# Making the second product of six more experts in rows of slots, and loading two gates earlier, in a mixture-of-experts block

## The chip, the cores and the metric

The kernel runs on one core of one Trainium2 chip. The core has five engines, each with a queue of its own: PE (TensorE, matrix products into PSUM banks), DVE (VectorE, elementwise work), ACT (ScalarE, activations and copies), POOL (GpSimd) and SP (SyncE, which here only issues DMAs). The metric is the device time of one execution in microseconds (us).

## What is computed

The block takes x (4 x 256 x 256, thus 1024 tokens of 256 numbers). A layer norm and a product with a quantized context come first, gated by a tanh; then a second layer norm and a mixture of experts, gated by another tanh. The mixture, cut to what matters:

```
logits = xt @ gate_w ; top_p, top_i = top 2 of softmax(logits)
for k in 0, 1:                       # each expert has 160 slots for each k: 320 in all
    buf[e, slot] = xt[token]         # tokens beyond an expert's 160 slots are dropped
    h = gelu(buf @ w1 + b1)          # 256 -> 1024
    y = h @ w2 + b2                  # 1024 -> 256   (the "second product")
    y = y + gelu(buf @ wd) @ wu      # low rank, 32
    out[token] += y[e, slot] * top_p
out += 0.2 * (the same block with shared weights, for all tokens)
x = x + tanh(g_ffn) * out
```

## The kernel before, in words

All products of the mixture are made from two float32 parts each (a rounded one and the rest, "hi" and "lo"), so that `products()` issues three matmuls for one tile (lines 742 to 744). Splitting weights into the parts is work of ACT (hi) and DVE (lo).

The work goes in units `u`. Units 0 to 2 and 11 are quarters of the tokens for the shared block; units 3 to 10 are the experts 0 to 7 (`NQ0` is 3, `LAST` is 10). For each unit PE makes `up(u)` (the first product, 8 tiles of the 1024 hidden numbers and one low-rank tile, each of 6 matmuls) and later `down(u)` (the second product). The order on PE is written out by hand: in the loop, unit u's second product is followed by the first product of unit u + 2. Each engine walks its own list in order and waits on semaphores.

The second product has two forms. In `down` an expert's result is made turned: the weights `w2` stand in the array and the 320 slots stream through, 2 halves of the 256 outputs x 8 hidden tiles x 3 products, with one low-rank matmul for each half. ACT then adds b2 (`expert_out`, which writes `yt`), PE turns the result back into rows of slots with six transposes (`expert_rows` on PE, line 954, in the middle of `up(u + 2)`), and DVE scales each row by its token's weight and writes `y_sb` (`expert_rows` on DVE). Experts 0 to 5 go this way. In `down_chunk` the hidden numbers stand in the array and the 256 outputs of `w2` stream through, once for each chunk of slots (128, 128 and 64): the result is in rows at once, b2 comes in through two extra rows of the low-rank matmul (`wu_st`, whose extra rows DVE fills in `split_wu`, line 1242), and DVE scales it in `chunk_rows`. Experts 6 and 7 go this way; `in_chunks(u)` says which.

POOL adds the rows of `y_sb` to the tokens' rows in memory with indirect DMAs (`add_rows`). It also gathers the tokens of later experts. PE turns gathered tokens for expert u + 2 with `dispatch(e, 0)` ahead of unit u's second product and `dispatch(e, 1)` inside it. Both use one PSUM bank, so the second half waits until DVE has taken the low part of the first (`dispatch_lo`, line 1282, behind all of DVE's `split_hidden`, lines 1252 to 1261, of the unit before).

At the start SP issues the loads: four quarters of x, two gates (one number each, spread over 128 partitions), the shared w1, sixteen small tensors, w2. ACT issues the context's four loads from its own queue. ACT's list then centres and scales x (`centre`, `scale_x`), waits for the gates, makes their tanh, loads the gelu table, and scales the context (`scale_ctx`); DVE makes the statistics, the scales and the rounding constants (`load_stats`, `round_x`, `round_ctx`).

Of the kernel before, what the change touches and what calls it, by code (L numbers as in the profile page):

```python
# [16 lines left out]
def flamingo_moe_block(nc, x, ctx_2048, g_xattn, g_ffn, gate_w, w1, b1, w2, b2, wd, wu,  # L17
# [5 lines left out]
    ALU = mybir.AluOpType  # L23
# [3 lines left out]
    P = 128  # L27
# [45 lines left out]
    with stack:  # L73
        def sb(name, shape, dt=f32):
            return stack.enter_context(nc.sbuf_tensor(name, shape, dt))
# [117 lines left out]
        hs = sb("hs", [LR + 2, 2, EC], f32r)  # L193
        yt = sb("yt", [P, KD, EC])

# [86 lines left out]
        def in_chunks(u):  # L282

            return LAST - 1 <= u <= LAST

# [4 lines left out]
        def downs(u):  # L290

            return sum(CH if in_chunks(v) else KD for v in range(u))
# [31 lines left out]
        def _(sp):  # L324
            for b in range(B):
                sp.dma_start(x_sb[:, TB * b:TB * (b + 1), :], xt_d[:, TB * b:TB * (b + 1), :]).then_inc(x_in[b], 16)  # L326
            sp.dma_start(gates[:, 0:1], g_xattn.rearrange(flat, a=1).broadcast_to([P, 1])).then_inc(gates_in, 16)
            sp.dma_start(gates[:, 1:2], g_ffn.rearrange(flat, a=1).broadcast_to([P, 1])).then_inc(gates_in, 16)
            sp.dma_start(w1_raw[:, :, :], sw1_d).then_inc(w1_in, 16)
            small = [  # L330
                (gw_raw[:, :, :], gate_w.rearrange("(k p) e -> p k e", p=P)),
                (wu_raw[LR:LR + 1, E, :], sb2.rearrange(flat, a=1)),
                (wu_raw[LR + 1:LR + 2, E, :], sb2.rearrange(flat, a=1)),
                (wu_raw[LR:LR + 1, E - 2:E, :], b2[E - 2:E, :].unsqueeze(0)),
                (wu_raw[LR + 1:LR + 2, E - 2:E, :], b2[E - 2:E, :].unsqueeze(0)),
                (bias_raw[0:E * FT, :], b1.rearrange("e (f p) -> (e f) p", p=P)),
# [58 lines left out]
        def _(act):  # L395
# [82 lines left out]

            def expert_out(u, d):

                act.wait_ge(down_ps, downs(u) + d + 1)
                c = E * FT + (u - NQ0) * KD + d
                act.activation(yt[:, d, :], ACC[d][:, 0:EC], ACT.Identity, bias=bias_t[:, c:c + 1]).then_inc(acc_free, 1)

            def centre(b):
# [48 lines left out]
            centre(0)  # L534
            scale_x(0)
            centre(1)
            act.wait_ge(gates_in, 32)
            act.activation(tanh_g[:, :], gates[:, :], ACT.Tanh).then_inc(tanh_done, 1)
            act.activation(warm[:, :], gates[:, :], ACT.Gelu)
            scale_ctx(0)  # L540
            centre(2)
# [50 lines left out]
            for u in range(2, UNITS - 2):  # L592
                e = u + 2 - NQ0
                if e < E:
                    dispatch_hi(e, 0)
                if u == LAST - 1:
                    break
                if new_set(u + 2):
                    split_w1(u + 2)
                if new_set(u + 1):  # L600
                    split_w2(u + 1, 0)
                if e < E:
                    dispatch_hi(e, 1)
                if not by_rows(u):
                    expert_out(u, 0)
                if new_set(u + 1):
                    split_w2(u + 1, 1)
                if not by_rows(u):
                    expert_out(u, 1)
                gelus(u + 2)  # L610
# [8 lines left out]
            for t in range(TB):  # L619
                i = NT - TB + t  # L620
                act.wait_ge(acc_free, KD * (LAST - 1) + t + 1)
                act.dma_start(out_d[i], x_sb[:, i, :]).then_inc(stored, 16)
# [116 lines left out]
        def _(pe):  # L739
# [162 lines left out]
            def down_chunk(u, c):  # L902
# [5 lines left out]
                dst = (*ACC, ROWS_A)[c][0:n, 0:D]  # L908
                if u == LAST:
                    pe.wait_ge(y_banks, CH * (E - 2) + c + 1)  # L910
                elif c < KD:
                    pe.wait_ge(acc_free, KD * (u - 1) + c + 1)
                else:
                    pe.wait_ge(y_banks, CH * (E - 2))
                for f in range(FT):
# [11 lines left out]
            def dispatch(e, g):  # L927
# [13 lines left out]
                last.then_inc(xg_ps, 1)  # L941

            def expert_rows(u):

                e = u - NQ0
                pe.wait_ge(acc_free, KD * (u + 1))
                if e:
                    pe.wait_ge(y_banks, CH * e)
                for bank, chunks in ((ROWS_A, (0, 1)), (ROWS_B, (2,))):
                    for c in chunks:  # L950
                        n = rows_of(c)
                        for d in range(KD):
                            spot = (c % 2) * D + d * P
                            last = pe.transpose(bank[0:n, spot:spot + P], yt[:, d, c * P:c * P + n], ident_f[:, :])  # L954
                    last.then_inc(y_ps, 1)

# [92 lines left out]
            for u in range(2, LAST - 1):  # L1049
                e = u + 2 - NQ0  # L1050
                if e < E:
                    dispatch(e, 0)
                down(u, 0, between={FT - 1: lambda: dispatch(e, 1)} if e < E else {})
                down(u, 1)
                up(u + 2, between={} if is_shared(u) else
                   {4: lambda: expert_rows(u), 6: slot_weights} if u == NQ0 else
                   {2 if u == LAST - 2 else 4: lambda: expert_rows(u)})
            for c in range(CH):
# [9 lines left out]
        def _(dve):  # L1068
# [217 lines left out]

            def expert_rows(u):
                e = u - NQ0
                if e >= 2:
                    dve.wait_ge(added[e - 2], 16 * CH)  # L1290
                for c in range(CH):
                    n, col = rows_of(c), e * CH + c
                    bank = ROWS_B if c == 2 else ROWS_A
                    if c != 1:
                        dve.wait_ge(y_ps, 2 * e + (2 if c == 2 else 1))
                    dve.tensor_scalar(y_sb[0:n, e % 2, c, :], bank[0:n, (c % 2) * D:(c % 2 + 1) * D], slot_w[0:n, col:col + 1],  # L1296
                                      None, ALU.mult).then_inc(y_banks, 1)

            def chunk_rows(u, c):

                e = u - NQ0
                if c == 0:
                    dve.wait_ge(added[e - 2], 16 * CH)
                n, col = rows_of(c), e * CH + c
                dve.wait_ge(down_ps, downs(u) + c + 1)
                dve.tensor_scalar(y_sb[0:n, e % 2, c, :], (*ACC, ROWS_A)[c][0:n, 0:D], slot_w[0:n, col:col + 1],
                                  None, ALU.mult).then_inc(y_banks, 1)
# [159 lines left out]
            for u in range(2, UNITS - 2):  # L1467
# [11 lines left out]
                if new_set(u + 1):  # L1479
                    for c in range(2):  # L1480
                        split_w2(u + 1, c)
                    split_wu(u + 1)
                if u == NQ0 + 1:
                    weights_of_slots()
                    expert_rows(NQ0)
                if is_shared(u):
                    shared_out(u)
                for p in range(PAIRS):
                    split_hidden(u + 2, p)
                    if p == (0 if u == LAST - 2 else 2) and u > NQ0:  # L1490
                        expert_rows(u)

# [47 lines left out]
```

## Time and profile before

| | |
|---|---|
| median of 3 runs | 234.91 us (234.84 to 234.96) |
| the profiled execution | 234.97 us |
| its span in the profile | 233.2 us |
| PE busy | 217.1 us (93%), 1642 matmuls |
| weight loads on PE | 207.8 us (89%) |
| DVE busy | 183.8 us (79%) |
| ACT busy | 146.7 us (63%) |
| POOL busy | 98.1 us (42%) |
| mean granted clock of PE | 0.985 |

Busy shares are means over the whole span. Matmuls overlap, and a matmul is shown from its start until its result is out, so the distance between two starts is what one costs in a full queue.

### The profile page before, as it was taken

What the parts mean: (1) busy time and instruction counts of PE and PEld (TensorE: products, weight loads), DVE (VectorE), ACT (ScalarE), POOL (GpSimd) and SP (SyncE); (2) the same over time, 40 slices, a digit from 0 to 9 for tenths busy, and PEclk for the clock granted to TensorE, in tenths of its full rate; (3) what the DMA queues carried; (4) which work ended last, traced back from release to release, by engine and by line L of the source; (5) the groups of instructions that cost most, each with busy time, mean ns of one, the idle gap of its engine ahead of it and who ended that gap; (6) DMA issues with size and microseconds to landing.
All of it is one profiled execution on the core that took longest, in us unless ns stands there. A gap on an engine that the chain in (4) does not pass through costs nothing.

```text
span 233.2 us, 4413 instructions
## 1 busy us (share of the span) xinstructions
PE 217.1 (93%) x1642; PEld 207.8 (89%) x1642; DVE 183.8 (79%) x385; ACT 146.7 (63%) x297; POOL 98.1 (42%) x94
## 2 busy tenths in 40 slices
PE   4665968999998999999999999999999999999995
PEld 2454866999998999999999999999999999999995
DVE  2989998998969489779969996895895896993541
ACT  2599979852576585667457584675665865813460
POOL 3350602300058997223000888587360452546600
PEclk9997699999999999999999999999999999999999
DMA  7799101149322602921731947848557349665551
GB/s 215 249 232 238 49 0 45 48 157 318 113 79 75 233 3 74 353 93 56 238 124 41 352 82 184 290 48 216 213 59 256 108 55 306 110 179 60 55 184 45
DMA packets 26124, 34.02 MB, mean 146 GB/s; under 512 B 4492, under 2 KB 22854, under 8 KB 26056
## 3 DMA queue, kind: packets, MB, share of 16 engines
q1 hardware_dynamic: 20760, 27.20, 36.3%
q0 software_dynamic: 3968, 5.25, 13.7%
q10 hardware_dynamic: 1376, 1.31, 1.7%
q8 instruction: 13, 0.21, 0.4%
q14 instruction: 7, 0.06, 0.1%
HBM read 28.77 MB, written 6.55 MB: 151 GB/s over the span
## 4 chain that ended last, share of the span: by engine, by line
PE 75%; DVE 14%; DMA 3%; ACT 3%; issue 2%; SPq 1%; POOL 0%; DVEq 0%; ACTq 0%
PE ps L742 23%; PE ps L743 22%; PE ps L744 22%; DMA gates<-in_g_ffn_dram 3%; PE ps L939 2%; PE ps L954 2%; DVE w_lo L1218 2%; PE ps L899 1%; DVE power L1137 1%; DVE cq_t L1344 1%; DVE x_sb L1186 1%; ACT xg L524 1%; DVE x_max L1145 1%; SPq L326 1%; PE ps L814 1%
## 5 line engine op out<-in xcount | busy, mean ns | idle before, releaser
L460 ACT ACTIVATE gl<-ps,bias_t 128x320 f32<-128x320 f32 (+1 forms) x96 | 48.6, 511 | 47.1 <-PE ps L744 46.8
L717 POOL DMA_INDIRECT acc_rows<-y_sb,tok_idx x24 | 43.6, 1817 | 56.3 <-DVE y_sb L1296 42.0
L1254 DVE TENSOR_TENSOR h_lo<-gl,h_hi 128x640 fp32r<-128x640 f32 (+1 forms) x48 | 37.3, 780 | 6.9 <-ACT h_hi L445 5.7
L704 POOL DMA_INDIRECT xg<-x_rows,tok_idx x24 | 27.6, 1152 | 33.9 <-DVE tok_idx L1354 19.4
L742 PE MATMUL ps<-xgt_hi,w_hi 128*128 128x320 f32 x128 | 40.3, 315 | 0.7 <-DVE xgt_lo L1282 0.7
L743 PE MATMUL ps<-xgt_lo,w_hi 128*128 128x320 f32 x128 | 39.6, 309 | 0.0
L744 PE MATMUL ps<-xgt_hi,w_lo 128*128 128x320 f32 x128 | 39.6, 309 | 0.0
L1252 DVE CAST h_hi<-gl 128x640 fp32r<-128x640 f32 x32 | 16.4, 511 | 17.1 <-ACT gl L460 16.9
L1218 DVE TENSOR_TENSOR w_lo<-w_raw,w_hi 128x1024 fp32r<-128x1024 f32 x20 | 23.6, 1218 | 3.5 <-ACT w_hi L405 3.5
L742 PEld LDWEIGHTS ps<-xgt_hi,w_hi 128*128 128x128 f32 x128 | 24.1, 188 | 0.9 <-DVE xgt_lo L1282 0.9
L743 PEld LDWEIGHTS ps<-xgt_lo,w_hi 128*128 128x128 f32 x128 | 24.1, 188 | 0.0
L744 PEld LDWEIGHTS ps<-xgt_hi,w_lo 128*128 128x128 f32 x128 | 24.1, 188 | 0.0
L405 ACT ACTIVATE w_hi<-w_raw 128x1024 fp32r<-128x1024 f32 x20 | 20.2, 1054 | 4.3 <-DMA w_raw<-in_L_ffn_w_dram 4.3
L742 PE MATMUL ps<-x2t_hi,w_hi 128*128 128x256 f32 x64 | 18.7, 292 | 2.8 <-DVE x2t_lo L1208 1.8
L742 PE MATMUL ps<-w_hi,h_hi 128*128 128x256 f32 (+1 forms) x72 | 20.7, 287 | 0.3 <-issue 0.3
L743 PE MATMUL ps<-w_lo,h_hi 128*128 128x256 f32 (+1 forms) x72 | 20.3, 282 | 0.0
L744 PE MATMUL ps<-w_hi,h_lo 128*128 128x256 f32 (+1 forms) x72 | 20.2, 281 | 0.0
L744 PE MATMUL ps<-x2t_hi,w_lo 128*128 128x256 f32 x64 | 18.0, 281 | 0.0
L743 PE MATMUL ps<-x2t_lo,w_hi 128*128 128x256 f32 x64 | 18.0, 281 | 0.0
L742 PEld LDWEIGHTS ps<-x2t_hi,w_hi 128*128 128x128 f32 x64 | 12.1, 189 | 3.5 <-DVE x2t_lo L1208 1.9
L742 PE MATMUL ps<-h_hi,w_hi_b 128*128 128x320 f32 x48 | 15.1, 315 | 0.0
L742 PE MATMUL ps<-h_hi,w_hi 128*128 128x320 f32 x48 | 15.1, 314 | 0.0
(204 smaller groups left out, 614.1 us busy)
## 6 DMA issues: line engine op xcount, KB each, us to landing
w_raw<-in_L_ffn_w_dram SPq DMA_DIRECT2D x16, 1024.0 KB, 5.7
w_raw<-in_L_ffn_sw_dram SPq DMA_DIRECT2D x4, 1024.0 KB, 7.0
x_sb<-in_x_dram SPq DMA_DIRECT2D x4, 256.0 KB, 4.8
ctx_sb<-in_ctx_dram ACTq DMA_DIRECT2D x4, 256.0 KB, 5.3
x_rows<-x SPq DMA_DIRECT2D x4, 256.0 KB, 2.1
acc_rows<-x_sb SPq DMA_DIRECT2D x4, 256.0 KB
wu_raw<-in_L_ffn_wu_dram SPq DMA_DIRECT2D x3, 256.0 KB
out_dram<-acc_rows SPq DMA_DIRECT2D x1, 768.0 KB, 5.2
```

The source lines that it names most:

```text
L405: act.activation(w1_hi[:, k, :], w1_raw[:, k, :], ACT.Copy).then_inc(w1_hi_done, 1)
L460: act.activation(gl[par][:, f, 0:n], src[:, 0:n], ACT.Gelu, bias=bias_t[:, c:c + 1]).then_inc(gelu_done, 1)
L704: pool.indirect_dma_start(out=xg[0:n, (e % 2) * CH + c, :], out_offset=None, in_=x2_rows[:, :], in_offset=bass.IndirectOffsetOnAxis(ap=tok ...
L717: pool.indirect_dma_start(out=acc_rows[:, :], out_offset=bass.IndirectOffsetOnAxis(ap=tok_idx[0:n, col:col + 1], axis=0), in_=y_sb[0:n, e ...
L742: pe.matmul(dst, hi, x_hi, start=first, stop=False)
L743: pe.matmul(dst, hi, x_lo, start=False, stop=False)
L744: return pe.matmul(dst, lo, x_hi, start=False, stop=last)
L939: last = pe.transpose(dispatch_bank(e, g)[:, spot:spot + n], xg[0:n, par * CH + c, k * P:(k + 1) * P], ident_f[0:n, 0:n])
L954: last = pe.transpose(bank[0:n, spot:spot + P], yt[:, d, c * P:c * P + n], ident_f[:, :])
L1218: dve.tensor_tensor(w1_lo[:, k, :], w1_raw[:, k, :], w1_hi[:, k, :].bitcast(f32), ALU.subtract).then_inc(w1_lo_done, 1)
L1252: dve.tensor_copy(hi, src).then_inc(h_hi_done, 1)
L1254: dve.tensor_tensor(lo, src, hi.bitcast(f32), ALU.subtract).then_inc(h_split, 1)
```

## The change

Three things change. All eight experts take the form in rows: `in_chunks` holds for units 3 to 10, `expert_out` and PE's `expert_rows` are gone, the loop calls `down_chunk` three times, with the second half of the dispatch behind the first chunk, and b2 is loaded for eight experts in place of two. On DVE the scaling of an expert's rows moves ahead of the hidden pairs of unit u + 2; for the first expert it stands, with the slots' weights, behind the third pair. At the start SP issues the two gates behind the first quarter of x only, and ACT takes their tanh and the gelu table right behind its first centring.

```diff
         def in_chunks(u):
-            return LAST - 1 <= u <= LAST
+            return NQ0 <= u <= LAST
...
+            load_rows(0)
             sp.dma_start(gates[:, 0:1], g_xattn.rearrange(flat, a=1).broadcast_to([P, 1])).then_inc(gates_in, 16)
             sp.dma_start(gates[:, 1:2], g_ffn.rearrange(flat, a=1).broadcast_to([P, 1])).then_inc(gates_in, 16)
+            for b in range(1, B):
+                load_rows(b)
...
-                (wu_raw[LR:LR + 1, E - 2:E, :], b2[E - 2:E, :].unsqueeze(0)),
-                (wu_raw[LR + 1:LR + 2, E - 2:E, :], b2[E - 2:E, :].unsqueeze(0)),
+                (wu_raw[LR:LR + 1, 0:E, :], b2.unsqueeze(0)),
+                (wu_raw[LR + 1:LR + 2, 0:E, :], b2.unsqueeze(0)),
...
-            def expert_out(u, d):
-
-                act.wait_ge(down_ps, downs(u) + d + 1)
-                c = E * FT + (u - NQ0) * KD + d
-                act.activation(yt[:, d, :], ACC[d][:, 0:EC], ACT.Identity, bias=bias_t[:, c:c + 1]).then_inc(acc_free, 1)
-
...
             centre(0)
-            scale_x(0)
-            centre(1)
             act.wait_ge(gates_in, 32)
             act.activation(tanh_g[:, :], gates[:, :], ACT.Tanh).then_inc(tanh_done, 1)
             act.activation(warm[:, :], gates[:, :], ACT.Gelu)
+            scale_x(0)
+            centre(1)
             scale_ctx(0)
...
-                if u == LAST:
-                    pe.wait_ge(y_banks, CH * (E - 2) + c + 1)
+                if u > NQ0:
+                    pe.wait_ge(y_banks, CH * (u - NQ0 - 1) + c + 1)
                 elif c < KD:
                     pe.wait_ge(acc_free, KD * (u - 1) + c + 1)
                 else:
-                    pe.wait_ge(y_banks, CH * (E - 2))
+                    pe.wait_ge(xg_lo_done, len(DG))
...
-            def expert_rows(u):
-
-                e = u - NQ0
-                pe.wait_ge(acc_free, KD * (u + 1))
...
-                down(u, 0, between={FT - 1: lambda: dispatch(e, 1)} if e < E else {})
-                down(u, 1)
-                up(u + 2, between={} if is_shared(u) else
-                   {4: lambda: expert_rows(u), 6: slot_weights} if u == NQ0 else
-                   {2 if u == LAST - 2 else 4: lambda: expert_rows(u)})
+                if is_shared(u):
+                    down(u, 0, between={FT - 1: lambda: dispatch(e, 1)})
+                    down(u, 1)
+                else:
+                    down_chunk(u, 0)
+                    if e < E:
+                        dispatch(e, 1)
+                    down_chunk(u, 1)
+                    down_chunk(u, 2)
+                up(u + 2, between={2: slot_weights} if u == NQ0 else {})
...
-                if c == 0:
+                if c == 0 and e >= 2:
                     dve.wait_ge(added[e - 2], 16 * CH)
...
-                if u == NQ0 + 1:
-                    weights_of_slots()
-                    expert_rows(NQ0)
+                if u > NQ0:
+                    for c in range(CH):
+                        chunk_rows(u, c)
                 if is_shared(u):
                     shared_out(u)
                 for p in range(PAIRS):
                     split_hidden(u + 2, p)
-                    if p == (0 if u == LAST - 2 else 2) and u > NQ0:
-                        expert_rows(u)
+                    if u == NQ0 and p == 2:
+                        weights_of_slots()
+                        for c in range(CH):
+                            chunk_rows(u, c)
```

On PE, in the second product of expert 0, around the second half of a dispatch (`ps<-ident_f,xg`), the order before is this; `hs` and `wu_st` are the low-rank parts:

```order
L743 MATMUL ps<-h_lo,w_hi_b 128x320
L744 MATMUL ps<-h_hi,w_lo_b 128x320
L939 MATMUL ps<-ident_f,xg 128x64 x2
L899 MATMUL ps<-hs,wu_st 128x320
L742 MATMUL ps<-h_hi,w_hi_b 128x320
L743 MATMUL ps<-h_lo,w_hi_b 128x320
```

After the change the same place reads:

```order
L736 MATMUL ps<-w_lo_b,h_hi 128x256
L737 MATMUL ps<-w_hi_b,h_lo 128x256
L918 MATMUL ps<-wu_st,hs 128x256
L932 MATMUL ps<-ident_f,xg 128x64 x2
L735 MATMUL ps<-w_hi_b,h_hi 128x256
L736 MATMUL ps<-w_lo_b,h_hi 128x256
```

The matmuls have 256 columns in place of 320, and the dispatch stands behind the first chunk's low-rank matmul instead of ahead of the first half's.

On DVE, in the loop's turn for expert 0 (the pairs are those of expert 2, `xgt_lo` is the low part of the dispatch of expert 3), the order before is:

```order
L1238 TENSOR_TENSOR wu_st<-wu_raw,wu_st 32x256
L1252 CAST h_hi<-gl 128x640
L1254 TENSOR_TENSOR h_lo<-gl,h_hi 128x640
...
L1258 CAST hs<-gl 96x320
L1261 TENSOR_TENSOR hs<-gl,hs 32x320
L1282 TENSOR_TENSOR xgt_lo<-ps,xgt_hi 128x2x128 x2
```

After the change it is:

```order
L1222 TENSOR_TENSOR wu_st<-wu_raw,wu_st 32x256
L1226 SCALAR_TENSOR_TENSOR wu_st<-wu_st,keep_row,wu_raw 2x256
...
L1348 COPY slot_w<-ps 128x24
L1350 TENSOR_TENSOR slot_w<-ps,slot_w 128x24 x2
L1278 TENSOR_SCALAR y_sb<-ps,slot_w 128x256 x2
L1278 TENSOR_SCALAR y_sb<-ps,slot_w 64x256
L1236 CAST h_hi<-gl 128x640
L1238 TENSOR_TENSOR h_lo<-gl,h_hi 128x640
L1242 CAST hs<-gl 96x320
L1245 TENSOR_TENSOR hs<-gl,hs 32x320
L1266 TENSOR_TENSOR xgt_lo<-ps,xgt_hi 128x2x128 x2
```

The weights of the slots and the three scalings of expert 0 now stand ahead of the fourth pair and of the dispatch's low part, and the bias row of `wu_st` (the second row) is new.

On ACT, at the start of the program (`xy` is the centred and then scaled x, `cy` the scaled context), the order before is:

```order
L489 ACTIVATE xy<-x_sb,neg_mean 128x256 x2
L495 ACTIVATE xy<-xy,x_gain 128x128 x4
L489 ACTIVATE xy<-x_sb,neg_mean 128x256 x2
L538 ACTIVATE tanh_g<-gates 128x2
L539 ACT_TABLE_LOAD
L539 ACTIVATE warm<-gates 128x2
L495 ACTIVATE cy<-ctx_sb,c_rec 128x128 x4
```

After the change it is:

```order
L486 ACTIVATE xy<-x_sb,neg_mean 128x256 x2
L533 ACTIVATE tanh_g<-gates 128x2
L534 ACT_TABLE_LOAD
L534 ACTIVATE warm<-gates 128x2
L492 ACTIVATE xy<-xy,x_gain 128x128 x4
L486 ACTIVATE xy<-x_sb,neg_mean 128x256 x2
L492 ACTIVATE cy<-ctx_sb,c_rec 128x128 x4
```

The tanh of the gates, the table load and the first use of it moved ahead of the first scaling of x.

## Rows read from the trace of the kernel before

**Rows 1.** The page: the chain that ended last, and two lines by slices.
```profile
PE 75%; DVE 14%; DMA 3%; ACT 3%; issue 2%; SPq 1%; POOL 0%; DVEq 0%; ACTq 0%
...
PE   4665968999998999999999999999999999999995
...
PEclk9997699999999999999999999999999999999999
```

**Rows 2.** Timeline of PE, expert 0's second half: start, length, instruction.
```profile
103.05 0.31 PE L742 MATMUL ps<-h_hi,w_hi_b 128*128 128x320 f32 x1
...
106.73 0.32 PE L742 MATMUL ps<-xgt_hi,w_hi 128*128 128x320 f32 x1
```

**Rows 3.** Timeline of PE, experts 6 and 7: first product, and first behind them.
```profile
200.10 0.28 PE L742 MATMUL ps<-w_hi_b,h_hi 128*128 128x256 f32 x1
...
217.97 0.28 PE L742 MATMUL ps<-x2t_hi,w_hi 128*128 128x256 f32 x1
```

**Rows 4.** Turning back: timeline of PE, and the group by form (count, busy, mean).
```profile
111.14 0.82 PE L954 MATMUL ps<-ident_f,yt 128*128 128x128 f32 x6
...
111.94 0.30 PE L743 MATMUL ps<-xgt_lo,w_hi 128*128 128x320 f32 x1
...
L954 PE MATMUL ps<-ident_f,yt 128*128 128x128 f32 x24 | 3.6, 272 | 0.0
```

**Rows 5.** Timeline of ACT at the start; idle time and its end in brackets.
```profile
8.13 1.28 ACT L495 ACTIVATE xy<-xy,x_gain 128x128 f32<-128x128 f32 x4 [1.75 <-DVE x_gain L1151]
...
11.14 0.20 ACT L538 ACTIVATE tanh_g<-gates 128x2 f32<-128x2 f32 x1 [0.94 <-DMA gates<-in_g_ffn_dram]
...
12.77 1.26 ACT L495 ACTIVATE cy<-ctx_sb,c_rec 128x128 f32<-128x128 f32 x4
```

**Rows 6.** Timeline of DVE at the start.
```profile
8.02 0.74 DVE L1096 BATCH_NORM_STATS2 stats<-x_sb 128x6 f32<-128x256 f32 x2
...
10.45 0.42 DVE L1137 TENSOR_SCALAR power<-xy 128x512 int32<-128x512 int32 x1
...
11.43 0.18 DVE L1128 RECIPROCAL c_rec<-c_unit 128x4 f32<-128x4 f32 x1
...
14.06 0.43 DVE L1137 TENSOR_SCALAR power<-cy 128x512 int32<-128x512 int32 x1 [0.48 <-ACT cy L495]
```

**Rows 7.** Issues of x and of the gates: issue's length and times, then us to landing.
```profile
L326 SPq DMA_DIRECT2D x_sb<-in_x_dram x4: 443/462/470, 0.8 to 2.3; - x4
DMA to landing us min/median/max: 3.4/4.8/6.4
...
L328 SPq DMA_DIRECT2D gates<-in_g_ffn_dram x1: 486/486/486, 3.3 to 3.3; - x1
...
DMA to landing us min/median/max: 7.2/7.5/7.8
```

**Rows 8.** Timeline of a dispatch: both halves on PE, DVE's low part between them.
```profile
115.92 0.60 PE L939 MATMUL ps<-ident_f,xg 128*128 128x128 f32 x4
...
117.93 0.76 DVE L1282 TENSOR_TENSOR xgt_lo<-ps,xgt_hi 128x256 fp32r<-128x256 f32 x2
...
119.96 0.33 PE L939 MATMUL ps<-ident_f,xg 64*128 64x64 f32 x2
```

**Rows 9.** Timeline of DVE in the turns of experts 0 and 1.
```profile
111.64 0.49 DVE L1252 CAST h_hi<-gl 128x640 fp32r<-128x640 f32 x1
...
115.80 0.49 DVE L1252 CAST h_hi<-gl 128x640 fp32r<-128x640 f32 x1 [0.28 <-ACT gl L460]
...
126.23 0.18 DVE L1376 COPY slot_w<-ps 128x24 f32<-128x24 f32 x1
...
126.89 1.26 DVE L1296 TENSOR_SCALAR y_sb<-ps,slot_w 128x256 f32<-128x256 f32 x3
```

**Rows 10.** A group of POOL on the page; DVE's first shared row at the end.
```profile
L717 POOL DMA_INDIRECT acc_rows<-y_sb,tok_idx x24 | 43.6, 1817 | 56.3 <-DVE y_sb L1296 42.0
...
227.58 0.48 DVE L1273 SCALAR_TENSOR_TENSOR x_sb<-ps,shared_c,x_sb 128x256 f32<-128x256 f32 x1 [1.39 <-PE ps L897]
```

More of the change, by code:

```diff
@@ L193, in flamingo_moe_block @@
         hs = sb("hs", [LR + 2, 2, EC], f32r)
-        yt = sb("yt", [P, KD, EC])
         with ExitStack() as turn:
@@ L324, in _, with load_rows @@
         def _(sp):
-            for b in range(B):
+            def load_rows(b):
                 sp.dma_start(x_sb[:, TB * b:TB * (b + 1), :], xt_d[:, TB * b:TB * (b + 1), :]).then_inc(x_in[b], 16)
+            load_rows(0)
             sp.dma_start(gates[:, 0:1], g_xattn.rearrange(flat, a=1).broadcast_to([P, 1])).then_inc(gates_in, 16)
             sp.dma_start(gates[:, 1:2], g_ffn.rearrange(flat, a=1).broadcast_to([P, 1])).then_inc(gates_in, 16)
+            for b in range(1, B):
+                load_rows(b)
             sp.dma_start(w1_raw[:, :, :], sw1_d).then_inc(w1_in, 16)
@@ L603, in _ @@
                     dispatch_hi(e, 1)
-                if not by_rows(u):
-                    expert_out(u, 0)
                 if new_set(u + 1):
                     split_w2(u + 1, 1)
-                if not by_rows(u):
-                    expert_out(u, 1)
                 gelus(u + 2)
@@ L620, in _ @@
                 i = NT - TB + t
-                act.wait_ge(acc_free, KD * (LAST - 1) + t + 1)
+                act.wait_ge(acc_free, KD * NQ0 + t + 1)
                 act.dma_start(out_d[i], x_sb[:, i, :]).then_inc(stored, 16)
@@ L941, in dispatch @@
                 last.then_inc(xg_ps, 1)
-            def expert_rows(u):
-                e = u - NQ0
-                pe.wait_ge(acc_free, KD * (u + 1))
[L947 to L955, printed above, removed]
             def slot_counts():
@@ L1285, in dispatch_lo @@
                 last.then_inc(xg_lo_done, 1)
[L1287 to L1297, printed above, removed]
             def chunk_rows(u, c):
                 e = u - NQ0
-                if c == 0:
+                if c == 0 and e >= 2:
                     dve.wait_ge(added[e - 2], 16 * CH)
```

## The prediction

> **What bounds the kernel now.** I read the chain that ended last first: 75% of it is PE, 14% DVE, and 3% is one DMA, the second gate [rows 1]. The line of PE's busy share by slices then splits the run in two. Up to about 75 us PE has gaps; after that every slice shows 9, at a granted clock of 9 tenths or more, until the last slice [rows 1]. In that stretch the reader should see that PE does not wait for anybody: what PE issues there is paid for in full. "Busy" alone does not prove it, because the durations overlap; starts do. From 103.05 to 106.73, 25 products of 320 columns start 0.147 us apart without a gap [rows 2], although each of them is shown as 0.31 long. So I count PE's cost from start to start throughout.
>
> At the beginning PE is not the bound. DVE and ACT are, and DVE waits there 0.48 us at 14.06 for ACT's scaled context, which stands behind the tanh of the gates [rows 5, 6]. At the end the first shared row waits 1.39 us for PE and not for the rows that are read back [rows 10]; the tail shifts with PE.
>
> **The second product in rows.** For experts 0 to 5 the kernel now makes 50 matmuls of 320 columns (8 hidden tiles x 3 products x 2 halves, and 2 low-rank ones). 25 of them take 106.73 - 103.05 = 3.68 us, 50 take 7.36 [rows 2]. The change makes 75 of 256 columns (three chunks of slots x 25). The last two experts have this form already: from 200.10 to 217.97 they take 17.87 us for 150 matmuls, 8.94 per expert, 0.119 each, and that includes the third chunk, which fills only 64 of 128 rows and issues as many columns as the others [rows 3]. Per expert: 8.94 - 7.36 = +1.58 us.
>
> The Trainium skill ("TensorE: Matmul & The Clock Gate", section "Back-to-back issue gap") gives an isolated gap of N/2.4 + 2.5 ns, thus 136 ns for 320 columns and 109 ns for 256, a bit under the rows here; with it, as an estimate, the product would cost +1.4 us per expert, and the whole sum would be about 1.2 us smaller. The rows have the very shapes, so they decide.
>
> **No turning back.** Six transposes per expert go. They start at 111.14, and the second product after them at 111.94 [rows 4]. One product fits in there at 0.147, so the six cost 0.65 us. Per expert the net is 1.58 - 0.65 = +0.93 us; six experts: **+5.6 us**. There is nothing for it to hide behind, as PE is the engine that sets the time there. ACT's two bias activations per expert go too, DVE's scaling of rows stays at three instructions. ACT waits for PE in that stretch (the first product's gelu is what it does next), so its saving is worth nothing.
>
> **Dispatch.** Its second half needs DVE's low part of the first (both share one bank). In before, the first half starts at 115.92, the low part ends at 117.93 + 0.76 = 118.69, that is 2.77 after, and the second half starts 4.04 after [rows 8]. Those 4.04 are 24 products (3.53) and 0.51 of transposes. Now the second half comes after 25 shorter ones: 0.51 + 2.98 = 3.49 us. 0.7 us of cover stay, so in the steady state I cost it at nothing. If the cover went by more than that, each expert would pay the excess.
>
> Once it does go. DVE's scaling for expert 0, with the weights of the slots, moves from the next expert's turn to behind the third pair of hidden tiles of expert 2. On the old clock: the up-product of expert 2 starts 1.58 later, at 108.3, and the first dispatch half after it at 115.92 + 1.58 - 0.65 = 116.85, so that the second half is due at 120.3. DVE starts its pairs at 111.64 [rows 9]; to this comes the new bias row of the low-rank weights, which I price like one scaling of 256 elements, 1.26/3 = 0.42 [rows 9]: 112.1. Three pairs take 115.80 - 0.28 - 111.64 = 3.88 us there, 1.29 each [rows 9], so two end at 114.6. The third waits for its gelu (an estimate: 6 tiles x 0.88 us after 108.3, then the slot weights and the gelu itself at some 0.7 each: 115.0) and ends at 116.3. Then come the weights of the slots, 126.89 - 126.23 = 0.66, the three scalings, 1.26, and what in before stands from 115.80 to 118.69 (the fourth pair, the low-rank part and the low part of the dispatch), 2.89 [rows 8, 9]: 121.1. PE would wait 0.8 us. I take **+0.6 us**; since the gelu's time is the loosest of these; bounds 0 and 1.2.
>
> In later experts the three scalings stand ahead of the first pair of u+2 and block DVE until the third chunk ends. Behind them stands only that pair, whose gelu cannot come before two more tiles (12 products, 1.8 us), so this costs nothing. The wait for the scatter-adds of two experts earlier moves earlier with them, but so do the adds: 24 of them take 43.6 us on POOL [rows 10], 5.5 us per expert, against some 35 us between an add and the wait for it. The bias row is 0.4 us of DVE per expert, in a DVE that waits for gelus anyway [rows 9].
>
> **Gates.** The two gate transfers were issued last and took 7.2 and 7.8 us to land; x took 3.4 to 6.4 [rows 7]. The last x, issued at 2.3, thus landed near 8.7, and the gates, issued one behind the other by 3.3, near 10.0 and 11.1, so that each gate adds about 1.2 us to its queue. Behind x_0 (landing 4.2) they would land near 5.4 and 6.6. ACT is free at 8.13 - 1.75 = 6.38 [rows 5]. Tanh and the gelu table, 12.77 - 11.14 = 1.63 us, then end at 8.2, in the hole in which ACT now waits for x's gain until 8.13. Scaling x starts 0.1 later; its user on DVE starts at 10.45 [rows 6], 1 us after it is ready. The context's scaling can then start when its factor is there, 11.43 + 0.18 = 11.6 [rows 6], in place of 12.77. DVE gets back its 0.48 wait, not more, as it is busy until 13.58. What is late next is DVE itself. So **-0.5 us**. Bounds: -1.1 if ACT's whole gain also shortens DVE's later waits, and 0 if x_1, now behind the gates, lands after the 8.02 at which DVE takes it [rows 6]; I put it near 8.0. Two more rows of b2 at 8 KB each ride behind w1 and are needed far later: nothing.
>
> **Sum.** The profiled execution took 234.97 us (span 233.2 and 1.8 around it), 0.06 over the median of 234.91. 234.97 + 5.6 + 0.6 - 0.5 = **240.7 us**.
>
> **The rivals.**
> - *The turning back is dearer than it looks* (the other sign: faster). A transpose is shown with a mean of 272 ns [rows 4]. If six cost 6 x 0.272 = 1.63 us, removing them would pay for the 1.58 of the longer product; the point from which it decides is 263 ns each. Then 234.97 - 0.3 - 0.5 = 234.2 with no late dispatch. Against it: the starts, 0.65 us for all six. The Trainium skill ("TensorE: Matmul & The Clock Gate", "Part 4: PE-mode transpose") speaks of about 275 ns per transpose in a kernel, of which a read of SBUF is the larger part. The trace agrees with the duration (272 ns) and shows the transposes overlapping, so it is no price in a queue. Chance 3%.
> - *The gates give much more.* The chain books 3% of the span on them. If the whole move of the landing, 11.1 to 6.6, were won, 234.97 + 6.2 - 4.5 = 236.7. Against it: DVE waits 0.48 us there in all. Even this would not make the kernel faster than before. Chance 4%.
> - *DVE becomes late at every dispatch.* If its pairs run into the second half each time by 0.6 us, as in the one case worked out, six more waits give 244.0. For it: cover of only 0.7 us. Against it: the three scalings, which in before stand between the second-last pairs, are moved ahead of them and free DVE there. Chance 6%.
> - *Nothing changes* (a wait on PE that I don't see takes up the columns): PE's starts leave no such room. 2%.
>
> **How the numbers follow.** The forecast has 85%; its own range is 239.5 (5.6 - 1.1, no late dispatch) to 242.0 (late by 1.2, no gain from the gates, and 0.3 for what a pace of 0.119 may miss). The rivals that end outside it have 15%, so the range for 8 in 10 is 239.3 to 242.0. About 0.2%, 0.5 us, is what a measurement tells from no change. Faster: 3% (the transposes). Same: 2%. Slower: 95%.
>
> **What the profile after would show.** PE's three chunks of an early expert span about 8.9 us and a dispatch (together 9.4), and the period from one expert's first dispatch half to the next grows by some 0.9. No transposes of the turned product. One PE wait for the low part of a dispatch in expert 0's turn or just behind it, and none later. Tanh near 6.6, no DVE wait near 14. I am wrong if the period grows by less than 0.7 or if PE has a wait in each period, or if the beginning moves by more than a microsecond.

## The result, and the profile after

The changed kernel takes 242.94 us (median of 4 runs, 242.68 to 243.21), the kernel before 234.94: 1.034 times as long (95% interval 1.0324 to 1.0360). The forecast was 240.7, its range ended at 242.0. The direction was right; the time is 2.2 us over the forecast.

The profiled execution after has a span of 240.9 us, before 233.2: 7.7 us more. I first split that by the times at which PE starts the first half of each dispatch, as they are the same four transposes in both kernels. The timeline of PE, kernel before, one row for each of experts 1, 2, 4 and 5 (that of expert 3 is in [rows 8], at 115.92):

```profile
83.68 0.60 PE L939 MATMUL ps<-ident_f,xg 128*128 128x128 f32 x4
...
98.48 0.60 PE L939 MATMUL ps<-ident_f,xg 128*128 128x128 f32 x4
...
132.75 0.60 PE L939 MATMUL ps<-ident_f,xg 128*128 128x128 f32 x4
...
149.60 0.60 PE L939 MATMUL ps<-ident_f,xg 128*128 128x128 f32 x4
```

The same view after the change, with the low-rank matmul that ends each chunk (L918) and the second half of the dispatch (L932, x2) in the turns of experts 0 and 1:

```profile
85.47 0.60 PE L932 MATMUL ps<-ident_f,xg 128*128 128x128 f32 x4
...
100.27 0.60 PE L932 MATMUL ps<-ident_f,xg 128*128 128x128 f32 x4
...
103.57 0.28 PE L918 MATMUL ps<-wu_st,hs 98*128 98x256 f32 x1
...
103.78 0.33 PE L932 MATMUL ps<-ident_f,xg 64*128 64x64 f32 x2
...
107.02 0.28 PE L918 MATMUL ps<-wu_st,hs 98*128 98x256 f32 x1
...
109.94 0.28 PE L918 MATMUL ps<-wu_st,hs 98*64 98x256 f32 x1
...
118.58 0.60 PE L932 MATMUL ps<-ident_f,xg 128*128 128x128 f32 x4
...
122.14 0.28 PE L918 MATMUL ps<-wu_st,hs 98*128 98x256 f32 x1
...
122.78 0.33 PE L932 MATMUL ps<-ident_f,xg 64*128 64x64 f32 x2 [0.36 <-DVE xgt_lo L1266]
...
136.99 0.60 PE L932 MATMUL ps<-ident_f,xg 128*128 128x128 f32 x4
...
154.70 0.60 PE L932 MATMUL ps<-ident_f,xg 128*128 128x128 f32 x4
```

Three things can be read off. The first of these rows is already 85.47 - 83.68 = 1.79 late, before any expert's second product. Expert 0's period, from one first half to the next, grows from 17.44 to 18.31, that is by 0.87, and a later one by 0.86 (136.99 to 154.70, 17.71 against 16.85). Expert 1's period alone grows by more, from 16.83 to 18.41, that is by 1.58: 0.87 and a further 0.71. With 0.87 for each of the six experts the sum is 1.79 + 6 x 0.87 + 0.71 = 7.7, the whole difference of the spans.

The rows behave as forecast. Between 107.02 and 109.94, the ends of two chunks, lie 25 matmuls at 0.117, and the 64-slot chunk costs as much as a full one. What is new stands at the two other places.

**The start.** The page's chain no longer names a gate but x itself (the share of DVE rises from 14% to 18%):

```profile
PE 72%; DVE 18%; DMA 3%; ACT 2%; issue 2%; SPq 1%; POOL 0%; DVEq 0%; ACTq 0%
PE ps L735 23%; PE ps L737 22%; PE ps L736 22%; DMA x_sb<-in_x_dram 3%; PE ps L932 2%; DVE w_lo L1202 2%; DVE stats L1080 1%; DVE power L1121 1%; PE ps L918 1%; DVE cq_t L1316 1%; DVE x_sb L1170 1%; DVE h_lo L1238 1%; ACT xg L521 1%; DVE x_max L1129 1%; PE ps L807 1%
```

From issue to landing x now takes a median of 8.7 us in place of 4.8, the gates 5.1 and 7.0 (the lines of x and of the gates in the profile after; the last line of each is us to landing):

```profile
L325 SPq DMA_DIRECT2D x_sb<-in_x_dram x4: 436/458/1927, 0.8 to 3.3; - x4
...
DMA to landing us min/median/max: 3.3/8.7/9.2
...
L328 SPq DMA_DIRECT2D gates<-in_g_xattn_dram x1: 452/452/452, 1.3 to 1.3; - x1
L329 SPq DMA_DIRECT2D gates<-in_g_ffn_dram x1: 432/432/432, 1.8 to 1.8; - x1
...
DMA to landing us min/median/max: 5.1/6.0/7.0
```

Issued at 1.29 and 1.79, the gates are there at 6.4 and 8.8, not at 5.4 and 6.6. The timelines of ACT and then of DVE, the rows that answer to [rows 5, 6]:

```profile
8.81 0.20 ACT L533 ACTIVATE tanh_g<-gates 128x2 f32<-128x2 f32 x1 [2.51 <-DMA gates<-in_g_ffn_dram]
...
14.04 1.28 ACT L492 ACTIVATE cy<-ctx_sb,c_rec 128x128 f32<-128x128 f32 x4 [1.24 <-DVE c_rec L1112]
```

```profile
7.29 0.69 DVE L1092 TENSOR_REDUCE c_max<-ctx_sb 128x4 f32<-128x512 f32 x1 [1.64 <-DMA ctx_sb<-in_ctx_dram]
...
10.61 0.75 DVE L1080 BATCH_NORM_STATS2 stats<-x_sb 128x6 f32<-128x256 f32 x2 [1.24 <-DMA x_sb<-in_x_dram]
...
15.89 0.41 DVE L1121 TENSOR_SCALAR power<-cy 128x512 int32<-128x512 int32 x1
```

DVE's 0.48 wait near 14 is gone, as wanted. In its place stand 1.64 for the second quarter of the context and 1.24 for the second quarter of x, which DVE takes at 10.61 in place of 8.02. The rounding of the context moves from 14.06 to 15.89. The context comes from ACT's queue, which the change does not touch.

What x and the context wait for shows in stretches of one microsecond (start:end and length, then the busy shares of PE, PEld, DVE, ACT and POOL, the clock, and at the end the DMA share and GB/s). After:

```profile
4.00:5.00 1.00, 1.00 (x7) 0.72 (x5) 0.89 (x5) 0.17 (x1) 0.00 (x0) 1.00 0.39 109
5.00:6.00 1.00, 0.79 (x5) 0.25 (x4) 0.65 (x2) 0.60 (x2) 0.66 (x3) 1.00 0.35 68
6.00:7.00 1.00, 1.00 (x10) 0.83 (x9) 0.00 (x0) 0.30 (x1) 0.45 (x1) 1.00 0.54 165
```

The same view of the kernel before has such a hole too, but at 8 to 10 us, behind the last quarter of x, where no engine waits for a load but ACT for the gates themselves:

```profile
8.00:9.00 1.00, 0.00 (x0) 0.00 (x0) 1.00 (x6) 0.87 (x3) 0.00 (x0) 1.00 0.32 85
```

From 4 to 7 us, with both gates under way, the DMA engines move 68 to 165 GB/s, against 284 to 390 in the microseconds around. The change put this hole in front of three quarters of x and beside the context. That the gates make it is a reading so far; the experiments below test it.

PE's granted clock is not the reason. In the changed kernel it is 0.50, the lower of its two levels (1.2 of 2.4 GHz), from 14 to 16 us, after PE did no work from 8 to 11; in the kernel before it is 0.50 from 21 to 27 us, after PE did none from 17 to 19. A run below with the same loss, the gates on POOL's queue, has it at full level throughout (the page's line by slices, after, then that run):

```profile
PEclk9979999999999999999999999999999999999999
...
PEclk9999999999999999999999999999999999999999
```

**The late dispatch.** DVE in expert 1's turn, the rows that answer to [rows 9]:

```profile
118.63 1.26 DVE L1278 TENSOR_SCALAR y_sb<-ps,slot_w 128x256 f32<-128x256 f32 x3
...
121.97 0.76 DVE L1266 TENSOR_TENSOR xgt_lo<-ps,xgt_hi 128x256 fp32r<-128x256 f32 x2
```

PE waits 0.36 for the low part. Ahead of that the first chunk of expert 1 took 122.14 - 118.58 = 3.56 where that of expert 0 took 3.30: it writes the bank from which DVE scales expert 0 at 118.63. That second wait, 0.26, the forecast did not have as such. Then the second half starts 0.64 after the chunk's low-rank matmul, where in expert 0's turn it was 0.21; that is 0.43, and both together make the 0.7.

### The profile page after: what moved, and what is told of

The parts are those of the page before. It is cut to its first block, busy times and chain, and to the rows that moved or that the text cites. A ratio compares the mean times of both kernels' runs of the same rounds, so it can differ in the third digit from the quotient of the medians.

```text
span 240.9 us, 4630 instructions
## 1 busy us (share of the span) xinstructions
PE 221.3 (92%) x1756; PEld 212.1 (88%) x1756; DVE 187.5 (78%) x391; ACT 140.3 (58%) x285; POOL 95.1 (39%) x94
## 4 chain that ended last, share of the span: by engine, by line
PE 72%; DVE 18%; DMA 3%; ACT 2%; issue 2%; SPq 1%; POOL 0%; DVEq 0%; ACTq 0%
PE ps L735 23%; PE ps L737 22%; PE ps L736 22%; DMA x_sb<-in_x_dram 3%; PE ps L932 2%; DVE w_lo L1202 2%; DVE stats L1080 1%; DVE power L1121 1%; PE ps L918 1%; DVE cq_t L1316 1%; DVE x_sb L1170 1%; DVE h_lo L1238 1%; ACT xg L521 1%; DVE x_max L1129 1%; PE ps L807 1%
## 5 line engine op out<-in xcount | busy, mean ns | idle before, releaser
L710 POOL DMA_INDIRECT acc_rows<-y_sb,tok_idx x24 | 39.1, 1629 | 55.5 <-DVE y_sb L1278 48.6
L735 PE MATMUL ps<-w_hi,h_hi 128*128 128x256 f32 (+1 forms) x144 | 41.5, 288 | 0.3 <-issue 0.3
L737 PE MATMUL ps<-w_hi,h_lo 128*128 128x256 f32 (+1 forms) x144 | 40.5, 281 | 0.0
L736 PE MATMUL ps<-w_lo,h_hi 128*128 128x256 f32 (+1 forms) x144 | 40.4, 281 | 0.0
L735 PE MATMUL ps<-w_hi_b,h_hi 128*128 128x256 f32 (+1 forms) x112 | 32.0, 286 | 0.0
L737 PE MATMUL ps<-w_hi_b,h_lo 128*128 128x256 f32 (+1 forms) x112 | 31.5, 281 | 0.0
L736 PE MATMUL ps<-w_lo_b,h_hi 128*128 128x256 f32 (+1 forms) x112 | 31.4, 280 | 0.0
L735 PEld LDWEIGHTS ps<-w_hi,h_hi 128*128 128x128 f32 (+1 forms) x144 | 25.4, 176 | 1.0 <-issue 0.5
L736 PEld LDWEIGHTS ps<-w_lo,h_hi 128*128 128x128 f32 (+1 forms) x144 | 25.5, 177 | 0.0
L737 PEld LDWEIGHTS ps<-w_hi,h_lo 128*128 128x128 f32 (+1 forms) x144 | 25.3, 176 | 0.0
```

Source lines behind the costliest of these rows:

```text
L710: pool.indirect_dma_start(out=acc_rows[:, :], out_offset=bass.IndirectOffsetOnAxis(ap=tok_idx[0:n, col:col + 1], axis=0), in_=y_sb[0:n, e ...
L735: pe.matmul(dst, hi, x_hi, start=first, stop=False)
L736: pe.matmul(dst, hi, x_lo, start=False, stop=False)
L737: return pe.matmul(dst, lo, x_hi, start=False, stop=last)
```

## The experiments

Two theories of the miss. **A, the gates' reads:** 128 reads of one number hold up the DMA engines, no matter whose transfers wait. **B, the order:** the gates are small and harmless, and what costs is ACT's tanh standing ahead of x's scaling, or anything at all put ahead of x on SP's queue. The runs of the kernel before had medians from 234.94 to 235.20 beside these.

**Parts of the change apart.** One run has the rows alone (SP's and ACT's start as before). Three have the start alone, on the kernel before: both edits, SP's order of loads, and ACT's order.

```diff
 # rows_only = the change without:           # start_dma: only this on the kernel before
-load_rows(0); gates; load_rows(1..3)        +load_rows(0); gates; load_rows(1..3)
-centre(0); tanh, warm; scale_x(0)           # start_act: only this
+scale_x(0); centre(1); tanh, warm           +centre(0); tanh, warm; scale_x(0); centre(1)
```

> The changed kernel with SP's loads and ACT's first activations as before. If the surplus over the forecast comes from the start (1.8 us late at expert 0's first dispatch): 234.9 + 5.9 = 240.8 us, between 240.5 and 241.1. If the rows themselves cost the surplus: about 242.9.

> The kernel before with the two edits at the start alone (gates behind the first quarter of x, tanh behind the first centring). Start theory: 234.9 + 1.8 = 236.7 us. Rows theory: 234.4 to 234.9.

> The kernel before with SP's order of loads alone; ACT's list as before. Theory that the gates' transfers hold x and the context up: still 1.3 to 1.8 us slower (236.2 to 236.7), with the second quarter of x landing near 10.5 us. Theory that ACT's list (tanh ahead of the scaling of x) costs the time: no loss, 234.4 to 235.0.

> The kernel before with ACT's list alone; the gates are issued last as before and land near 11.1 us. Then the scaling of x starts near 12.8 in place of 8.1 and DVE's rounding of x, which stands at 10.45, waits until about 14.1; about 3 us slower (237.5 to 238.5) by either theory, since here ACT surely waits. It shows what the wait for the gates is worth in that place.

Measured: rows alone 241.05 (240.92 to 241.09), both start edits 237.15 (236.75 to 237.5), SP's order alone 236.95 (236.46 to 237.31), ACT's order alone 238.11 (237.9 to 238.3). The rows cost 6.1, where the sum had 6.2; the start costs 1.9 to 2.2, and SP's order by itself makes the whole of it (2.0, a little over the 1.3 to 1.8 expected). ACT's order without early gates is worse (+3.2), since tanh then waits 4.72 us for them:

```profile
11.17 0.20 ACT L536 ACTIVATE tanh_g<-gates 128x2 f32<-128x2 f32 x1 [4.72 <-DMA gates<-in_g_ffn_dram]
```

So the loss is on the DMA side, and theory B is left with its second half, the place ahead of x.

**Twice the reads.** SP's order alone, each gate loaded a second time into a spare tile.

```diff
+sp.dma_start(spare_g[:, 0:1], g_xattn ... broadcast_to([P, 1]))
+sp.dma_start(spare_g[:, 1:2], g_ffn ... broadcast_to([P, 1]))
```

> start_dma with each gate issued twice (the second copy into a spare tile), so that four such transfers stand ahead of the second quarter of x. If each transfer holds the queue for its own time (1.1 us as between the landings of before, or 2.2 as between those of after): 237 + 2.2 to 4.4 = 239.2 to 241.4 us. If what costs is one latency that is paid once: 237 as start_dma.

Measured 239.13 (238.81 to 239.31), 2.2 over SP's order alone: two more transfers of 512 bytes cost as much as the first two (just under the 239.2 at which the expectation's range began). DVE now waits for x_1 until 12.78:

```profile
12.78 0.75 DVE L1105 BATCH_NORM_STATS2 stats<-x_sb 128x6 f32<-128x256 f32 x2 [3.82 <-DMA x_sb<-in_x_dram]
```

**The same packets from 128 addresses.** SP's order alone; in place of each gate, a column of 128 rows of x is loaded. This kernel leaves the gates out, so its output is not the block's; it serves for the time alone.

```diff
-sp.dma_start(gates[:, 0:1], g_xattn ... broadcast_to([P, 1]))
+sp.dma_start(gates[:, 0:1], x_rows[0:P, 0:1], ...)   # and column 1 for the second
```

> start_dma with the two gates replaced by columns 0 and 1 of 128 rows of x: 128 packets of 4 bytes as before, but from 128 different addresses (the gates' values are changed by this). If the number of tiny packets costs: 236.5 to 237.3 us, as start_dma. If 128 reads of one and the same address cost: near 235.

Measured 234.06 (234.0 to 234.37), 0.996 of before (0.9949 to 0.9977): 2.9 us faster than with the reads of one address, and 0.9 faster than before, which is more than the "near 235" expected. The transfers land 3.5 and 3.9 us after their issue, and the hole is gone (landing, then the microseconds 4 to 6):

```profile
DMA to landing us min/median/max: 3.5/3.7/3.9
...
4.00:5.00 1.00, 1.00 (x7) 0.72 (x5) 0.72 (x3) 0.17 (x1) 0.00 (x0) 1.00 0.93 280
5.00:6.00 1.00, 0.63 (x4) 0.13 (x3) 1.00 (x5) 0.44 (x2) 0.50 (x3) 1.00 1.08 295
```

As many reads of 4 bytes each, at the same place of the same queue, cost nothing. So B falls: neither the place nor the number or size of the reads makes the loss. What is left is that all 128 read the same number. The gates also lie in other tensors than x; the run gates_row2 below reads each of these tensors once, at the same place, and loses nothing.

**Another queue.** The gates from POOL's queue, so that nothing stands ahead of x on SP's.

```diff
-sp.dma_start(gates[:, 0:1], ...)   # both
+pool.dma_start(gates[:, 0:1], ...) # both, first in POOL's list
```

> The kernel before with the gates issued by POOL as its first instructions, on POOL's own queue, and gone from SP's; ACT's list as before. If the loss is one of order on SP's queue: no loss, 234.4 to 235.0 us, with x_1 landing near 6. If the tiny packets hold the DMA engines for all queues: the context's second quarter is late again (7.3 in place of 6.0) and the time is 236 or more.

Measured 236.86 (236.68 to 238.32): as bad as SP's order alone. Now it is the context, from ACT's queue, that is late twice:

```profile
6.85 0.69 DVE L1108 TENSOR_REDUCE c_max<-ctx_sb 128x4 f32<-128x512 f32 x1 [0.99 <-DMA ctx_sb<-in_ctx_dram]
...
12.26 0.69 DVE L1108 TENSOR_REDUCE c_max<-ctx_sb 128x4 f32<-128x512 f32 x1 [1.48 <-DMA ctx_sb<-in_ctx_dram]
```

The Trainium skill ("DMA: Bandwidth & Descriptors", section "Issuing engines are not separate DMA queues") says that transfers issued by different engines end up on the same 16 DMA engines and interleave there. This run agrees: another queue moved the delay from x to the context, and the time, 236.86 against 236.95, is the same within the spread.

**One packet for each gate.** The gates go into one partition, and PE spreads them by a product with a row of ones. First issued ahead of x, then (gates_row2) behind x_0 as in the change; ACT's order is the change's.

```diff
+sp.dma_start(gate_row[0:1, 0:1], g_xattn)          # and g_ffn
+pe.matmul(H_PS[0][:, 0:2], one_row[:, :], gate_row[:, :])
-act.activation(tanh_g[:, :], gates[:, :], ACT.Tanh)
+act.activation(tanh_g[:, :], H_PS[0][:, 0:2], ACT.Tanh)
```

> The kernel before with the gates loaded first of all, but into one partition (one number each), and spread over 128 partitions by a matmul with a row of ones, from whose bank ACT takes the tanh behind its first centring. Both theories of the transfers: two packets cost nothing, DVE's wait of 0.48 at 14.06 goes: 234.2 to 234.7 us, a gain of 0.3 to 0.7. If the tanh's place ahead of the scaling of x costs something: 235.0 or more.

> The kernel before, with both gates loaded behind the first quarter of x as in the change, but each by one packet into one partition, and spread over the 128 partitions by a one-row product on PE; ACT's order as in the change. If the 128 reads of one address are what cost time, the place is harmless: the last x lands as in the kernel before, tanh runs near 8, and the time is that of the run with distinct addresses, about 234.1 (233.9 to 234.4). If anything put ahead of x_1 costs what it cost in the change, 236 or more. If the one-row product on PE is what ate the gain in the earlier one-partition run, 235.3 again.

Ahead of x: 235.28 (234.98 to 235.6), ratio 1.0009 (1.0000 to 1.0019), a miss. Its trace shows why: x_0 is issued 0.7 us later, and DVE starts 1.3 us later, at 5.53 in place of about 4.2, which eats the gain:

```profile
5.53 0.75 DVE L1102 BATCH_NORM_STATS2 stats<-x_sb 128x6 f32<-128x256 f32 x2 [5.53 <-DMA x_sb<-in_x_dram]
```

Behind x_0: 234.26 (234.0 to 234.94), ratio 0.9966 (0.9955 to 0.9976), as expected. It beats both kernels. Tanh runs at 6.33, where the forecast had put it (near 6.6; the expectation of this run said near 8), and DVE waits 0.18 for x_1:

```profile
6.33 0.15 ACT L542 ACTIVATE tanh_g<-ps 128x2 f32<-128x2 f32 x1
...
8.13 0.75 DVE L1106 BATCH_NORM_STATS2 stats<-x_sb 128x6 f32<-128x256 f32 x2 [0.18 <-DMA x_sb<-in_x_dram]
```

**The same mend in the changed kernel.** Until here the gates were mended in the kernel before only.

> The changed kernel, in which only the two gates' loads are mended: one packet each into one partition, at the same place behind the first quarter of x, and spread by a one-row product on PE. If the 128 reads of one address are the whole loss at the start, it is the run with the rows alone (241.05) less what the same mend gave the kernel before (0.8): 240.2 (239.9 to 240.6), which is near the forecast. If the early place of tanh, or the two rows of b2, cost time too, 241 or more.

Measured 240.17 (239.93 to 240.95): 2.8 less than the changed kernel. With gates that don't hold up the DMA engines the change costs 5.2, and the time is 0.5 under the forecast of 240.7, inside its range.

**The price of turning back.** The kernel before with each transpose issued twice.

```diff
-    last = pe.transpose(bank[...], yt[...], ident_f)
+    for _ in range(2):
+        last = pe.transpose(bank[...], yt[...], ident_f)
```

> The kernel before, with each of the six transposes of every early expert's result issued twice. By the starts, six transposes cost 0.65 us in the queue: six experts x 0.65 = +3.9, thus 238.9 (238.4 to 239.5). By their shown duration, 272 ns each: 6 x 1.63 = +9.8, thus 244.8.

Measured 238.78 (238.49 to 238.94): +3.7, that is 3.7/36 = 0.10 us for one transpose, though each still shows 272 ns. The rival that prices them by their duration falls.

```profile
L955 PE MATMUL ps<-ident_f,yt x72: 272/272/273, 111.0 to 198.4; 128*128 128x128 f32 x48, 128*64 128x128 f32 x24
```

**The late dispatch.** Two runs start from the rows alone (241.05): scale_early makes the scaling of expert 0 one pair earlier, weights_early the weights of the tokens (3.3 us of DVE) ahead of the splitting of w1. after_mended is the changed kernel with the one-packet gates and the early weights; scale_first is after_mended with the scaling two pairs earlier.

```diff
-    if u == NQ0 and p == 2:          # weights_of_slots, chunk_rows
+    if u == NQ0 and p == 1:          # scale_early; scale_first: p == 0
...
+if u == NQ0: weights_of_tokens()     # weights_early, after_mended, scale_first
 split_w1(u + 2) ; dispatch_lo(e, 1)
-if u == NQ0: weights_of_tokens()
```

> The run with the rows alone (241.05), in which only the weights of the slots and the three scalings of expert 0 move one pair of hidden tiles earlier on DVE. If the two waits of PE in expert 1's turn (for the low part of the dispatch and for the freed bank, 0.6 to 0.9 in all) come from DVE's work standing too late, 240.2 to 240.5. If moving it only delays the pairs, and with them PE, 241.0 or more.

> The run with the rows alone (241.05), in which DVE makes the weights of the tokens (3.3 us) ahead of the splitting of expert 2's w1 in place of behind it, thus while it waits 2.3 us for that w1. If the late dispatch of expert 1's turn is set by the sum of DVE's work behind the landing of w1, both waits of PE there (0.36 and 0.5 in that run's trace) go: 240.2 to 240.5. If it is set by the place of the scaling or by the gelus, it stays at 241.0.

> Both mends on the changed kernel: one-packet gates and the weights of the tokens ahead. If they add up, 0.6 to 0.8 below the run with the one-packet gates alone: 239.5 (239.2 to 239.9). What is left over the kernel before, less the 0.8 that the gates give, is the price of the rows: six experts x 0.87 = 5.2, thus 234.3 + 5.2. If only one of the two waits counts, it is level with one of the two runs beside it.

> The run with both mends (240.03), in which the slots' weights and the scalings of expert 0 stand behind the first pair of hidden tiles in place of the third, where DVE then waits 1.0 us for a gelu. If the late dispatch has two level limits (DVE's sum of work from the landing of w1, and the scalings behind the gelu of the third pair), doing both takes it away: the low part of the dispatch is then ready 0.8 us earlier, PE waits neither for it nor for the bank, and the time falls by 0.36 + 0.25 to 239.4 (239.1 to 239.7). If a third limit stands there, it stays at 240.0.

Measured: scale_early 241.23 (240.87 to 241.3) and weights_early 241.07 (240.72 to 241.49), both misses, no gain; after_mended 240.03 (239.95 to 240.58), against 240.17 with the gates' mend alone, so no gain either; scale_first 239.38 (239.31 to 240.52), as expected, 0.65 below after_mended. With the scaling earlier, DVE's last wait ahead of the low part (120.51), for the high part of w1, ends at 103.34: its sum of work from there on is the limit.

```profile
103.34 2.36 DVE L1198 TENSOR_TENSOR w_lo<-w_raw,w_hi 128x1024 fp32r<-128x1024 f32 x2 [1.60 <-ACT w_hi L404]
...
120.51 0.76 DVE L1262 TENSOR_TENSOR xgt_lo<-ps,xgt_hi 128x256 fp32r<-128x256 f32 x2
```

With the weights earlier, it waits for gelus ahead of the second (1.01) and the third pair (0.41, shown), and the scaling behind that pair is the limit:

```profile
115.44 0.49 DVE L1232 CAST h_hi<-gl 128x640 fp32r<-128x640 f32 x1 [0.41 <-ACT gl L459]
...
117.36 1.26 DVE L1274 TENSOR_SCALAR y_sb<-ps,slot_w 128x256 f32<-128x256 f32 x3
```

The two limits were nearly level. With both taken away, the second half of the dispatch follows the first chunk at once and the period is 133.51 - 115.80 = 17.71, as in later experts (scale_first, timeline of PE):

```profile
115.80 0.60 PE L935 MATMUL ps<-ident_f,xg 128*128 128x128 f32 x4
...
119.11 0.28 PE L921 MATMUL ps<-wu_st,hs 98*128 98x256 f32 x1
...
119.33 0.33 PE L935 MATMUL ps<-ident_f,xg 64*128 64x64 f32 x2
...
133.51 0.60 PE L935 MATMUL ps<-ident_f,xg 128*128 128x128 f32 x4
```

The trace of the rows alone shows what that first limit does to a start that is not late. PE begins the dispatch in expert 1's turn there at 116.48, 2.1 us before the changed kernel, but DVE gets w1's high part only 1.1 us sooner (103.21 against 104.34). PE then waits more, also for the scaling (PE's waits: total, times, longest), and expert 1's period is 18.92, 1.2 over 17.71:

```profile
PE ps L731 <- DVE y_sb L1274: 0.5, 1, 0.5
```

So part of what a better start gains is lost again at this place, as long as DVE's work there stays in the way.

What is left over the kernel before with the same gates, 239.38 - 234.26 = 5.1 us, is the rows' own price for six experts: 0.85 each.

**The change turned round.** The one-packet gates, and expert 6 turned as well, so that expert 7 alone is in rows; its six transposes stand behind the ninth product of expert 7's first chunk.

```diff
-return LAST - 1 <= u <= LAST
+return u == LAST
...
+down_chunk(LAST, c, between={} if c else {2: lambda: expert_rows(LAST - 1)})
```

> The one-packet gates behind the first quarter of x, and the change's idea turned round: expert 6, in rows in the kernel before, is made turned like experts 0 to 5, so that expert 7 alone is in rows. If an expert costs 0.9 us more in rows than turned, this is 0.9 below the run with the one-packet gates beside it: near 233.2 (232.9 to 233.6). If the rows cost something only in the first experts' turns, no difference from it. If the later scatter-adds of expert 6 reach the end, it is slower than it.

Measured 235.15 (234.72 to 236.47): 0.9 slower than the run with the gates beside it, not 0.9 faster; the third case of the expectation. PE does end earlier: the last low-rank matmul of expert 7 starts at 216.18 in place of 217.18, 1.0 earlier. But expert 6's rows are ready only when its whole result is, the adds of expert 7 start at 218.38 in place of 214.27, and the rows that are read back for the end come late (DVE, the last two rows of the output):

```profile
227.85 0.49 DVE L1285 SCALAR_TENSOR_TENSOR x_sb<-ps,shared_c,x_sb 128x256 f32<-128x256 f32 x1 [3.34 <-DMA x_sb<-acc_rows]
228.90 0.48 DVE L1285 SCALAR_TENSOR_TENSOR x_sb<-ps,shared_c,x_sb 128x256 f32<-128x256 f32 x1 [0.56 <-PE ps L906]
```

Even so the last row is scaled 1.0 earlier than in the run beside it (229.90 there). The rest is lost in the stores: the copy of the other output rows is issued at 226.5 in place of 223.8, and the last rows' stores, which there took 1.8 us to land, take 3.6 to 3.9 beside it:

```profile
L630 ACTq DMA_DIRECT2D out_dram<-x_sb x2: 366/1278/2191, 228.4 to 229.4; - x2
L396 SPq DMA_DIRECT2D out_dram<-acc_rows x1: 523/523/523, 226.5 to 226.5; - x1
...
DMA to landing us min/median/max: 3.6/3.9/4.8
```

## Why the forecast was wrong, point by point

- **The second product and the transposes** (+0.93 per expert, 5.6): right in kind, a little high. The periods grew by 0.87, the runs give 0.85 each, 5.1 in all. Doubling the transposes gave 0.10 us for one, where the starts had given 0.65/6 = 0.11. The longer product alone thus cost 0.87 + 0.62 = 1.49 per expert, against the 1.58 read from the rows. The prediction's estimate from the Trainium skill ("TensorE: Matmul & The Clock Gate", section "Back-to-back issue gap") was 1.4; it would lower the sum by 6 x 0.18 = 1.1, not 1.2.
- **The late dispatch** (+0.6): measured 0.71 in the trace after, 0.65 to 0.8 in the runs, 1.2 in the trace of the rows alone, where PE comes there earlier. The time was about right and the cause half so: the place behind the third pair is one limit, DVE's sum of work since w1 another that is nearly level with it, and part of PE's wait is for the bank of the first chunk.
- **Later dispatches, adds, bias rows at nothing**: right. After expert 1 no PE wait for DVE is left until the end.
- **The gates** (-0.5, bounds -1.1 to 0): this is the step that failed. It measured +1.9 (242.94 - 241.05), and +2.2 on the kernel before. The step said: "Behind x_0 (landing 4.2) they would land near 5.4 and 6.6", from "each gate adds about 1.2 us to its queue". They landed at 6.4 and 8.8, and x_1, "near 8.0", at 10.6. The cost was taken as time in one queue and x_1 as its only victim; it is time of the DMA engines, which the context's loads lose as well. One of the prediction's own signs of being wrong, a beginning that moves by more than a microsecond, came true. The bound of 0 for a late x_1 was wrong in the same way: what DVE waits for there reaches the first dispatch (1.79) and the end. The hole behind 8 us in the trace of before would have told it; I read landings, not the DMA share. The part of the step on ACT and DVE was sound, and even low: with one packet for each gate the same place gained 0.8 on the kernel before and 0.9 on the rows (240.17 against 241.05), where the step had 0.5.
- **The rivals**: all four are out. None of them let the gates cost anything. In the third, six more waits of 0.6 add up to 244.3, not 244.0, and the range's upper end adds up to 242.1, not 242.0. Neither changes the account.

So the miss of 2.2 is 2.4 at the gates, 0.1 to 0.2 at the late dispatch, and about -0.4 for the rows.

## What to carry to other kernels

A transfer is not small because its bytes are few: before moving one ahead of others, read the DMA share and GB/s in the microseconds in which it now runs, and ask who else would be loading in them, on any queue. Here a number that all partitions need was better loaded once and spread on chip than read 128 times (234.26 against 237.15). And where a wait has been priced by one limit, look for a second that is level with it: taking away either by itself showed nothing here.

## What the runs showed of the hardware

A transfer of 128 reads of one 4-byte number in HBM, ahead of x, cost this kernel 1.1 to 1.4 us (two more of them: +2.2 us; two of them in place of two from 128 rows: +2.9), and the DMA share falls to 0.35 to 0.54 meanwhile. 128 reads of 4 bytes from 128 rows cost nothing that could be measured (234.06, against 234.26 with one packet for each gate; share 0.93 to 1.08). Why the reads of one number hold up the engines is not shown by these runs.
